# The softmax product moved from VectorE to GpSimd, in both layers of a cross-attention pair

## The chip, the cores and the metric

The kernel runs on the 8 cores of one Trainium2 chip. Each core computes 8 of the 64 batch rows and exchanges nothing with the others. The metric is the device time of the slowest core, in microseconds (us); the time before is the median of 3 runs. A core has TensorE (PE in the profile; PEld is its weight load), VectorE (DVE), ScalarE (ACT), GpSimd (POOL) and the queue SyncE (SP), which issues the transfers.

## What is computed

Two attention layers follow each other on x [64, 128, 128], with a context of 77 rows. Both have 16 heads of 64 columns. Cut to what matters here:

```python
# layer 0 (grouped heads, rotary embedding)
q = rope(rmsnorm(x) @ Wq); k, v = rope(kv @ Wk), kv @ Wv
scores = q @ k.T / 8 + mask                 # [16 heads, 128, 77] for each batch row
attn = softmax(scores) @ v                  # max, exp, sum, divide
x1 = x + attn @ Wo; x1 = x1 + silu-gated MLP(rmsnorm(x1))
# layer 1 (relative positions and segments)
scores = ((q + cb) @ k.T + rel_shift((q + pb) @ r.T) + segments) / 8 - 1e30 * mask
attn = softmax(scores) @ v
y = layernorm(attn @ Wo + x1); out = layernorm(MLP(y) + y)
```

## The kernel before

Everything is written out by hand: each engine has its own list of instructions, in an order that is fixed in its `step0` and `step1`, and engines meet at semaphores. The main loop counts steps from -3 to 18. In step t, `step0(t)` does layer 0 and `step1(t - 9)` layer 1, so layer 0 runs first for all 8 batch rows and layer 1 starts at step 8. One step finishes a softmax for the next batch row (f = t + 1) while it takes the row before (m = t) through the values, the output projection and the MLP. Layer 0 also prepares the query of row t + 2.

The scores of one row are one tile P of 128 partitions by 16 heads times 77 columns. All work on it goes in two halves of 8 heads (616 columns). For each half:

- VectorE adds the mask (L1059) or the position terms T (L1194) to the scores in PSUM, and takes the maximum (L1062, L1198) into MX;
- GpSimd subtracts MX (`centre`, L1375); ScalarE takes the exponential (`exps`, L819);
- VectorE sums (L1068) and inverts (L1070) into RS, and multiplies P by it (L1072); these three are `normalise`;
- TensorE transposes P (`transpose_probs`, L433), ScalarE moves the result into PT (L773), and TensorE multiplies it by the values (L439 in layer 0, L568 in layer 1).

Other instructions that the prediction speaks of:

- GpSimd, layer 0: `rope_cos` (L1381, the cosine product of the next query into T), and `rope_keys` (L1392 to L1396, which ends in the rotated keys KA); `mask_table` (L1428, L1432), once each on the 128x1232 tile WM.
- VectorE, layer 0: `rope_sin` (L1080, L1081), and `rope` (L1092), which adds the cosine and sine products. TensorE transposes the sum (L412) and the keys (L405), both ahead of the next scores (L422).
- GpSimd, layer 1, behind `centre`: `masked_positions` (L1446, BD), `segments` (L1440, T), the two reciprocal roots of the layer norms (L1450), and a bias (L1455).
- VectorE, layer 1, behind `normalise`: the attention residual (L1218), statistics and centred rows of both norms (L1227 to L1236), `add_positions` (L1183, which needs BD and T), the normed rows (L1251), and then the MLP residual of the next step (L1214). TensorE's transpose L585 waits for L1214. In TensorE's list behind L585 stand half of the next values and the second half of the scores (L545), which the next second `centre` needs.

Of the kernel before, what the change touches and what calls it, by code (L numbers as in the profile page):

```python
# [107 lines left out]
def build(nc, d, out):  # L108
    with ExitStack() as ctx:
# [939 lines left out]
        def _(dve):  # L1049
# [14 lines left out]
            def normalise(f, k, s, RS):  # L1064
                h = slice(8 * k, 8 * k + 8)
                dve.wait_ge(s["p_ready"], 2 * f + k + 1)
                at_least(dve, s["p_normed"], 2 * f)
                nc.vector.tensor_reduce(RS[:, h], P[:, h, :], AX.X, ALU.add).then_inc(s["sum_ready"], 1)  # L1068
                dve.wait_ge(s["sum_ready"], 2 * f + k + 1)
                nc.vector.reciprocal(RS[:, h], RS[:, h]).then_inc(s["sum_inv"], 1)  # L1070
                dve.wait_ge(s["sum_inv"], 2 * f + k + 1)
                nc.vector.tensor_tensor(P[:, h, :], P[:, h, :], bcast_last(RS[:, h], C), ALU.mult).then_inc(s["p_normed"], 1)  # L1072

            def rope_sin(f):
                dve.wait_ge(a["q_out"], 2 * (f + 1))
# [296 lines left out]
        def _(pool):  # L1372
            def centre(f, k, s, MX):
                pool.wait_ge(s["s_max"], 2 * f + k + 1)
                nc.gpsimd.tensor_tensor(P[:, 8 * k:8 * k + 8, :], P[:, 8 * k:8 * k + 8, :],  # L1375
                                        bcast_last(MX[:, 8 * k:8 * k + 8], C), ALU.subtract).then_inc(s["s_centred"], 1)

            def rope_cos(f):
                pool.wait_ge(a["q_out"], 2 * (f + 1))
                at_least(pool, a["qt_ready"], 2 * f)  # L1380
                nc.gpsimd.tensor_tensor(QA[:, :, :], QE[:, :].rearrange("p (n d) -> p n d", d=D), bcast_mid(rope_q[:, 0:D], NH),  # L1381
                                        ALU.mult).then_inc(a["q_cos"], 1)
# [74 lines left out]
            def step0(t_):  # L1457
                p = t_ % 2
                if active(t_ - 1):
                    rstd_mlp(t_ - 1)  # L1460
                if active(t_ + 1):
                    centre(t_ + 1, 0, a, MX0)
                if active(t_ + 3) and t_ > -1:
                    split_low(t_ + 3, 1 - p)
                if active(t_ + 1):
                    centre(t_ + 1, 1, a, MX0)
                if t_ == -1:
                    split_low(t_ + 3, 1 - p)
                if active(t_ + 3) and t_ > FIRST_STEP + 1:
                    rstd_x(t_ + 3, 1 - p)  # L1470
                if active(t_ + 2) and t_ + 2 > 0:
                    rope_cos(t_ + 2)
                if active(t_ + 2):
                    rope_keys(t_ + 2)
                if t_ == FIRST_STEP + 1:
                    split_low(t_ + 3, 1 - p)
                    rstd_x(t_ + 3, 1 - p)
                if t_ == -1:
                    bias_columns()
                if t_ == 4:  # L1480
                    mask_table()
                if t_ == 5:
                    mask_table_again()

            def step1(s):
                p = s % 2
                if active(s + 1):
                    centre(s + 1, 0, e, MX1)
                if active(s + 1):
                    centre(s + 1, 1, e, MX1)  # L1490
                if s + 2 == 0 or GB <= s + 2 < B:
                    masked_positions(s + 2, p)
                if active(s + 2):
                    segments(s + 2)
                if active(s):
                    rstd1(0, s)
                if active(s - 2):
                    rstd1(1, s - 2)
                if active(s):
                    residual_bias(s, p)  # L1500
                if 0 < s + 3 < GB:
                    masked_positions(s + 3, 1 - p)
# [73 lines left out]
```

## Time and profile before

| what | us |
|---|---|
| time, median of 3 runs | 351.93 (350.57 to 356.66) |
| span of the profiled execution, slowest core | 350.7 |
| spans of the 8 cores | 344.7 to 350.9 |
| busy: TensorE / VectorE / ScalarE / GpSimd | 298.4 / 263.6 / 173.0 / 167.7 |

The span runs from the first to the last instruction of a core. The profiled execution lies 1.2 us under the median of the timed runs. A timeline row gives the start, the duration, the engine, the line and the tiles; what stands in brackets at its end is the idle time of the engine before it and what ended that time. A duration holds any time in which the instruction was held up after it had begun.

### The profile page before, as it was taken

How to read it: one execution, taken by the hardware profiler on the slowest of the kernel's cores; microseconds unless marked ns; L12 is line 12 of the kernel's file. 1: busy time of each engine (PE TensorE's matmuls, PEld its weight loads, DVE VectorE, ACT ScalarE, POOL GpSimd, SP SyncE). 2: the span in 40 equal slices, each digit the busy share in tenths (PEclk: the TensorE clock that was granted, in tenths of full speed). 3: DMA queues.
4: the chain of work that ended last, by engine and by line, in shares of the span. 5: the costliest groups of instructions: out<-in, count | busy, mean ns of one | idle time of the engine just before them, and what ended most of it. 6: DMA issues, size and time to landing. Idle time of an engine off the chain costs nothing.

```text
span 350.7 us, 5864 instructions; the slowest of 8 cores (344.7 to 350.9 us)
## 1 busy us (share of the span) xinstructions
PE 298.4 (85%) x2048; PEld 257.6 (73%) x2048; DVE 263.6 (75%) x440; ACT 173.0 (49%) x370; POOL 167.7 (48%) x147
## 2 busy tenths in 40 slices
PE   0787988889898987949988997999999889898973
PEld 0575766758694966929886896888998779788863
DVE  2799397989998697996635779693675885979854
ACT  3467777666643453632424114453466357544641
POOL 0749192837364291671104407253314775759221
PEclk9987799999996998997999899899999999999998
DMA  6997010101044000000555300213450113000000
GB/s 144 257 289 202 1 31 2 32 0 33 2 189 91 10 2 7 2 0 9 203 204 199 97 5 0 101 65 138 185 190 27 48 60 109 0 9 1 9 8 22
DMA packets 14932, 26.20 MB, mean 75 GB/s; under 512 B 5507, under 2 KB 10680, under 8 KB 14776
## 3 DMA queue, kind: packets, MB, share of 16 engines
q1 hardware_dynamic: 14904, 25.84, 22.9%
q8 instruction: 16, 0.26, 0.3%
q14 instruction: 12, 0.10, 0.1%
HBM read 16.54 MB, written 9.29 MB: 74 GB/s over the span
## 4 chain that ended last, share of the span: by engine, by line
PE 41%; DVE 25%; issue 17%; POOL 12%; ACT 2%; DMA 2%; DVEq 0%; SPq 0%; POOLq 0%
PE ps L513 6%; PE ps L422 5%; PE ps L496 4%; PE ps L545 4%; DVE RS L1068 4%; POOL BD L1446 4%; PE ps L433 3%; DVE P L1072 3%; POOL rs L1450 3%; POOL P L1375 3%; PE ps L439 3%; PE ps L465 3%; DVE QB L1080 2%; POOL T L1440 2%; PE ps L412 2%
## 5 line engine op out<-in xcount | busy, mean ns | idle before, releaser
L1375 POOL TENSOR_TENSOR P<-P,MX 128x616 f32<-128x616 f32 x32 | 39.7, 1242 | 91.6 <-DVE MX L1198 52.3
L773 ACT COPY PT<-ps 77x512 f32<-77x512 f32 x64 | 34.2, 585 | 37.5 <-PE ps L433 37.5
L433 PE MATMUL ps<-ident,P 128*77 128x128 f32 x256 | 36.7, 291 | 17.6 <-DVE P L1072 17.3
L1072 DVE TENSOR_TENSOR P<-P,RS 128x616 f32<-128x616 f32 x32 | 48.7, 1522 | 1.1
L433 PEld LDWEIGHTS ps<-ident,P 128*77 128x77 f32 x256 | 29.7, 154 | 22.8 <-DVE P L1072 22.5
L819 ACT ACTIVATE P<-P 128x616 f32<-128x616 f32 x32 | 23.0, 718 | 12.8 <-POOL P L1375 12.8
L782 ACT COPY AT<-ps 128x512 f32<-128x512 f32 x32 | 18.8, 588 | 21.2 <-PE ps L568 13.1
L1194 DVE TENSOR_TENSOR P<-ps,T 128x616 f32<-128x616 f32 x16 | 12.7, 795 | 21.1 <-PE ps L545 21.1
L1416 POOL TENSOR_TENSOR rs<-ms,halfneg 128x1 f32<-128x1 f32 x8 | 4.8, 600 | 48.9 <-DVE ms L1115 48.9
L1068 DVE TENSOR_REDUCE RS<-P 128x8 f32<-128x616 f32 x32 | 25.0, 783 | 1.1 <-ACT P L819 1.1
L1446 POOL TENSOR_TENSOR BD<-BD,WM 128x1232 f32<-128x1232 f32 x8 | 23.4, 2925 | 1.3 <-DMA BD<-bd_scratch 1.3
L1450 POOL TENSOR_TENSOR rs<-ve,halfneg 128x1 f32<-128x1 f32 x16 | 13.3, 842 | 18.4 <-DVE ve L1234 18.4
L422 PE MATMUL ps<-KT,QT 128*128 128x154 f32 x128 | 20.9, 317 | 0.8 <-ACT KT L790 0.8
L412 PEld LDWEIGHTS ps<-ident,T 128*128 128x128 f32 x64 | 9.0, 172 | 16.9 <-DVE T L1092 13.7
L1440 POOL TENSOR_TENSOR T<-segf,DS 128x1232 f32<-128x1232 f32 x8 | 20.4, 2544 | 2.0 <-DVE QT L1208 2.0
L1059 DVE TENSOR_TENSOR P<-ps,MK 128x616 f32<-128x616 f32 x16 | 12.7, 796 | 11.3 <-PE ps L422 11.2
L422 PEld LDWEIGHTS ps<-KT,QT 128*128 128x128 f32 x128 | 19.2, 208 | 1.7 <-ACT KT L790 1.5
L885 ACT COPY ev<-ps 128x432 f32<-128x432 f32 x16 | 8.2, 520 | 23.3 <-PE ps L513 20.4
L496 PE MATMUL ps<-x1T,wq 128*128 128x128 f32 x128 | 19.2, 314 | 0.6 <-DVE HT L1101 0.6
L439 PE MATMUL ps<-PT,VA 77*64 77x512 f32 x64 | 19.1, 724 | 0.0
L496 PEld LDWEIGHTS ps<-x1T,wq 128*128 128x128 f32 x128 | 18.2, 227 | 1.2 <-DVE HT L1101 0.9
L412 PE MATMUL ps<-ident,T 128*128 128x128 f32 x64 | 11.4, 335 | 9.0 <-DVE T L1092 9.0
(158 smaller groups left out, 770.8 us busy)
## 6 DMA issues: line engine op xcount, KB each, us to landing
bd_scratch<-ev SPq DMA_DIRECT2D x32, 216.0 KB, 2.5
BD<-bd_scratch SPq DMA_DIRECT2D x8, 848.5 KB, 5.5
w_scratch<-BD SPq DMA_DIRECT2D x1, 1648.0 KB, 7.3
wo<-in_wo_dram SPq DMA_DIRECT2D x2, 512.0 KB, 8.1
WM<-w_scratch SPq DMA_DIRECT2D x1, 616.0 KB, 4.9
P<-in_wq_dram SPq DMA_DIRECT2D x2, 256.0 KB, 5.0
XT<-in_xT_dram SPq DMA_DIRECT2D x8, 64.0 KB
XC<-in_x_dram SPq DMA_DIRECT2D x8, 64.0 KB
```

Source lines behind the costliest of these rows:

```text
L412: mm = nc.tensor.transpose(ps[:, 6 + k, (c % 4) * S:(c % 4 + 1) * S], QA[:, 2 * c:2 * c + 2, :].rearrange("q u d -> q (u d)"), ident[:, :])
L422: mm = nc.tensor.matmul(ps[:, S_BANKS[2 * k + i // 2], (i % 2) * 2 * C:(i % 2 + 1) * 2 * C], QT0[:, 4 * k + i, :], KT0[:, k, :, :].rearran ...
L433: mm = nc.tensor.transpose(ps[0:C, S_BANKS[n], (slot % 4) * S:(slot % 4 + 1) * S], P[:, slot, :], ident[:, :])
L439: mm = nc.tensor.matmul(ps[half(u), k, :], VA0[p][:, 2 * k + u, :], PT[:, 8 * k + u:8 * k + 8:2, :], start=True, stop=True)
L496: mm = nc.tensor.matmul(ps[:, banks[k], i * S:(i + 1) * S], t["wq1"][:, c * 128:(c + 1) * 128], x1T[:, b, :], start=True, stop=True)
L773: nc.scalar.copy(PT[:, 4 * n:4 * n + 4, :], ps[0:C, S_BANKS[n], :].rearrange("c (n q) -> c n q", n=4)).then_inc(s["pt_out"], 1)
L1068: nc.vector.tensor_reduce(RS[:, h], P[:, h, :], AX.X, ALU.add).then_inc(s["sum_ready"], 1)
L1072: nc.vector.tensor_tensor(P[:, h, :], P[:, h, :], bcast_last(RS[:, h], C), ALU.mult).then_inc(s["p_normed"], 1)
L1375: nc.gpsimd.tensor_tensor(P[:, 8 * k:8 * k + 8, :], P[:, 8 * k:8 * k + 8, :], bcast_last(MX[:, 8 * k:8 * k + 8], C), ALU.subtract).then_in ...
L1440: nc.gpsimd.tensor_tensor(T[:, :, :], bcast_mid(seg[:, :], NH), bcast_last(DS[:, :], C), ALU.mult).then_inc(e["t_seg"], 1)
L1446: nc.gpsimd.tensor_tensor(BD[p][:, :, 0:C], BD[p][:, :, 0:C], WM[:, :, :], ALU.add).then_inc(e["bd_masked"], 1)
L1450: nc.gpsimd.tensor_tensor(rs[:, k, :], ve[:, k, :], halfneg[:, 0:1], ALU.pow).then_inc(e[f"rstd{k + 1}"], 1)
```

## The change

`normalise` on VectorE ends with the reciprocal. Its third instruction, the product of P with the broadcast reciprocal sums, becomes `weigh` on GpSimd, for both halves, in both layers. In GpSimd's list the two `weigh` of a row stand one behind the other: in layer 0 behind `centre`, `split_low` and `rstd_x` and ahead of `rope_cos`; in layer 1 behind both `centre` and ahead of `masked_positions` and `segments`. VectorE no longer waits for the reciprocal, and may overwrite a half of RS when GpSimd is through with it.

```diff
             def normalise(f, k, s, RS):
                 h = slice(8 * k, 8 * k + 8)
                 dve.wait_ge(s["p_ready"], 2 * f + k + 1)
-                at_least(dve, s["p_normed"], 2 * f)
+                at_least(dve, s["p_normed"], 2 * f - 1 + k)
                 nc.vector.tensor_reduce(RS[:, h], P[:, h, :], AX.X, ALU.add).then_inc(s["sum_ready"], 1)
                 dve.wait_ge(s["sum_ready"], 2 * f + k + 1)
                 nc.vector.reciprocal(RS[:, h], RS[:, h]).then_inc(s["sum_inv"], 1)
-                dve.wait_ge(s["sum_inv"], 2 * f + k + 1)
-                nc.vector.tensor_tensor(P[:, h, :], P[:, h, :], bcast_last(RS[:, h], C), ALU.mult).then_inc(s["p_normed"], 1)
...
+            def weigh(f, k, s, RS):
+                h = slice(8 * k, 8 * k + 8)
+                pool.wait_ge(s["sum_inv"], 2 * f + k + 1)
+                nc.gpsimd.tensor_tensor(P[:, h, :], P[:, h, :], bcast_last(RS[:, h], C), ALU.mult).then_inc(s["p_normed"], 1)
...
                 if active(t_ + 3) and t_ > FIRST_STEP + 1:
                     rstd_x(t_ + 3, 1 - p)
+                if active(t_ + 1):
+                    weigh(t_ + 1, 0, a, RS0)
+                    weigh(t_ + 1, 1, a, RS0)
                 if active(t_ + 2) and t_ + 2 > 0:
                     rope_cos(t_ + 2)
...
                 if active(s + 1):
                     centre(s + 1, 1, e, MX1)
+                if active(s + 1):
+                    weigh(s + 1, 0, e, RS1)
+                    weigh(s + 1, 1, e, RS1)
                 if s + 2 == 0 or GB <= s + 2 < B:
                     masked_positions(s + 2, p)
```

In layer 1, one of the later steps on GpSimd, before (the two `centre`, BD, T, the two roots, the bias):

```order
L1375 TENSOR_TENSOR P<-P,MX 128x616 x2
L1446 TENSOR_TENSOR BD<-BD,WM 128x16x77
L1440 TENSOR_TENSOR T<-segf,DS 128x1232
L1450 TENSOR_TENSOR rs<-ve,halfneg 128x1 x2
L1455 TENSOR_TENSOR QT<-HN,rows 128x128
```

The same step on GpSimd after (the line numbers have moved by -2 or +3):

```order
L1373 TENSOR_TENSOR P<-P,MX 128x616 x2
L1379 TENSOR_TENSOR P<-P,RS 128x616 x2
L1449 TENSOR_TENSOR BD<-BD,WM 128x16x77
L1443 TENSOR_TENSOR T<-segf,DS 128x1232
L1453 TENSOR_TENSOR rs<-ve,halfneg 128x1 x2
L1458 TENSOR_TENSOR QT<-HN,rows 128x128
```

Both products stand ahead of BD, T and the roots.

In layer 0, an ordinary step on GpSimd before:

```order
L1375 TENSOR_TENSOR P<-P,MX 128x616
L1402 TENSOR_TENSOR rstd<-ms,halfneg 128x2
L1381 TENSOR_TENSOR T<-QE,rope_q 128x1024
L1392 TENSOR_TENSOR KA<-KS,rope_k 77x256
L1393 TENSOR_TENSOR KR<-KS,rope_k 77x4x32
L1394 TENSOR_TENSOR KR<-KS,rope_k 77x4x32
L1396 TENSOR_TENSOR KA<-KA,KR 77x256
```

The same step on GpSimd after:

```order
L1373 TENSOR_TENSOR P<-P,MX 128x616
L1405 TENSOR_TENSOR rstd<-ms,halfneg 128x2
L1379 TENSOR_TENSOR P<-P,RS 128x616 x2
L1384 TENSOR_TENSOR T<-QE,rope_q 128x1024
L1395 TENSOR_TENSOR KA<-KS,rope_k 77x256
L1396 TENSOR_TENSOR KR<-KS,rope_k 77x4x32
L1397 TENSOR_TENSOR KR<-KS,rope_k 77x4x32
L1399 TENSOR_TENSOR KA<-KA,KR 77x256
```

The query's cosine product and the keys are now behind both products. TensorE's, ScalarE's and SyncE's lists are unchanged.

## Rows read from the trace of the kernel before

**Rows 1.** The page: busy time, granted clock in 40 slices, chain that ended last.

```profile
PE 298.4 (85%) x2048; PEld 257.6 (73%) x2048; DVE 263.6 (75%) x440; ACT 173.0 (49%) x370; POOL 167.7 (48%) x147
...
PEclk9987799999996998997999899899999999999998
...
PE 41%; DVE 25%; issue 17%; POOL 12%; ACT 2%; DMA 2%; DVEq 0%; SPq 0%; POOLq 0%
```

**Rows 2.** Who waited for whom: us in total, times, longest.

```profile
PE ps L433 <- DVE P L1072: 17.5, 18, 2.1
```

**Rows 3.** The product on VectorE: the page's group, and its durations.

```profile
L1072 DVE TENSOR_TENSOR P<-P,RS 128x616 f32<-128x616 f32 x32 | 48.7, 1522 | 1.1
...
L1072 DVE TENSOR_TENSOR P<-P,RS x32: 799/1093/2803, 27.9 to 332.8; 128x616 f32<-128x616 f32 x32
```

**Rows 4.** Timeline of GpSimd, layer 1, later steps: start, duration.

```profile
283.41 1.22 POOL L1375 TENSOR_TENSOR P<-P,MX 128x616 f32<-128x616 f32 x1 [1.94 <-DVE MX L1198]
284.58 3.13 POOL L1446 TENSOR_TENSOR BD<-BD,WM 128x1232 f32<-128x1232 f32 x1
287.67 2.82 POOL L1440 TENSOR_TENSOR T<-segf,DS 128x1232 f32<-128x1232 f32 x1
...
300.13 1.22 POOL L1375 TENSOR_TENSOR P<-P,MX 128x616 f32<-128x616 f32 x1 [3.86 <-DVE MX L1198]
...
314.93 1.22 POOL L1375 TENSOR_TENSOR P<-P,MX 128x616 f32<-128x616 f32 x1 [1.94 <-DVE MX L1198]
```

**Rows 5.** Timeline of VectorE, the same stretch of layer 1.

```profile
284.30 0.98 DVE L1072 TENSOR_TENSOR P<-P,RS 128x616 f32<-128x616 f32 x1
...
286.53 1.84 DVE L1072 TENSOR_TENSOR P<-P,RS 128x616 f32<-128x616 f32 x1
...
289.48 1.43 DVE L1236 SCALAR_TENSOR_TENSOR QT<-QT,mv,rows 128x128 f32<-128x128 f32 x2
290.83 1.43 DVE L1183 TENSOR_TENSOR T<-T,BD 128x1232 f32<-128x1232 f32 x1
```

**Rows 6.** Timeline of TensorE, layer 1.

```profile
310.31 0.30 PE L585 MATMUL ps<-ident,HN 128*128 128x128 f32 x1 [0.28 <-DVE QT L1214]
```

**Rows 7.** Timeline of TensorE and VectorE, earlier steps of layer 1.

```profile
216.18 1.10 PE L433 MATMUL ps<-ident,P 128*77 128x128 f32 x8 [2.15 <-DVE P L1072]
...
252.66 2.41 DVE L1072 TENSOR_TENSOR P<-P,RS 128x616 f32<-128x616 f32 x1
```

**Rows 8.** Timeline of GpSimd, an ordinary step of layer 0.

```profile
84.56 2.38 POOL L1381 TENSOR_TENSOR T<-QE,rope_q 128x1024 f32<-128x1024 f32 x1
...
89.08 1.16 POOL L1396 TENSOR_TENSOR KA<-KA,KR 77x256 f32<-77x256 f32 x1
```

**Rows 9.** Timeline of VectorE, the same step of layer 0.

```profile
84.79 2.80 DVE L1072 TENSOR_TENSOR P<-P,RS 128x616 f32<-128x616 f32 x1
...
91.43 1.23 DVE L1092 TENSOR_TENSOR T<-T,QB 128x1024 f32<-128x1024 f32 x1
```

**Rows 10.** Timeline of TensorE, the same step of layer 0.

```profile
90.74 1.94 PE L439 MATMUL ps<-PT,VA 77*64 77x512 f32 x8
...
93.64 0.30 PE L405 MATMUL ps<-ident,KA 77*128 77x77 f32 x2
```

**Rows 11.** Timeline of TensorE, the next step of layer 0.

```profile
108.07 1.53 PE L433 MATMUL ps<-ident,P 128*77 128x128 f32 x8 [0.97 <-DVE P L1072]
109.53 3.68 PE L439 MATMUL ps<-PT,VA 77*64 77x512 f32 x8
113.14 1.97 PE L412 MATMUL ps<-ident,T 128*128 128x128 f32 x8
```

**Rows 12.** Stretches: us, busy by engine, granted TensorE clock (1.00 is 2.4 GHz).

```profile
109.00:111.00 2.00, 2.00 (x7) 0.75 (x8) 1.97 (x4) 0.94 (x2) 0.00 (x0) 0.50 0.72 152
```

**Rows 13.** Timeline of VectorE and GpSimd around the first mask table; TensorE behind it.

```profile
128.94 3.42 DVE L1080 TENSOR_TENSOR QB<-QE,rope_q 128x512 f32<-128x512 f32 x1
132.28 0.68 DVE L1081 TENSOR_TENSOR QB<-QE,rope_q 128x512 f32<-128x512 f32 x1
...
129.56 2.24 POOL L1428 TENSOR_TENSOR WM<-WM,WC 128x1232 f32<-128x1232 f32 x1
...
134.28 1.09 PE L412 MATMUL ps<-ident,T 128*128 128x128 f32 x8 [2.24 <-DVE T L1092]
```

## Prediction

> **What bounds the kernel now.** I read the page first, then the chain of waits, then the timelines of all engines for one step of each kind. The page shows no single bound: TensorE is busy 85% of the span and VectorE 75%, and the chain that ended last runs over TensorE 41%, VectorE 25% and GpSimd 12%, with 17% in which nothing shown was waited for [rows 1]. So the question is not whether VectorE gets lighter, but which engine's list ends last in each kind of step.
>
> The product that moves costs VectorE 48.7 us in 32 instructions of 1.52 us on average, but 0.80 us at best and 2.80 at worst [rows 3]. The difference is GpSimd. In layer 0 the product at 84.79 takes 2.80 us [rows 9] because GpSimd's cosine product runs from 84.56 to 86.94 [rows 8]. At 128.94 a VectorE product takes 3.42 us where its twin takes 0.68, while GpSimd works on the keys and the mask table [rows 13]. A VectorE instruction with two operands in SBUF and a GpSimd instruction thus exclude each other, and it works in both directions: T on GpSimd takes 2.82 us [rows 4], where BD had ended at 287.71 and VectorE's waiting product ended only at 288.37 [rows 5]. The waiting VectorE product went first, and T began its work after it. I use that as the order of service: one waiting VectorE instruction gets in between two of GpSimd.
>
> TensorE waits for the product 18 times, 17.5 us in total [rows 2]. That is the prize.
>
> **The price of the product on GpSimd.** The nearest row is `centre`, the same tile, shape and broadcast with a subtraction: 1.22 us [rows 4]. Other rows bound it for a multiplication or another broadcast: 2.24 x 616/1232 = 1.12 [rows 13] and 2.38 x 616/1024 = 1.43 [rows 8]. I take 1.22. It is 0.42 more than VectorE's best, and less than VectorE's mean.
>
> The trace says 1.22 against 0.80, a ratio of 1.5 for this very shape. The Trainium skill (GPSIMD Engine Reference, Engine selection) advises VectorE for elementwise work and calls GpSimd about 2 times slower for two inputs; by that a product would cost 1.60. It is a rival below, worked out from the 0.80.
>
> **Layer 1, the three ordinary late steps.** A step lasts from one second `centre` to the next: 300.13 to 314.93 is 14.8 us [rows 4]. The loop is: second `centre`, BD, T, `add_positions`, both normed rows, the residual L1214, TensorE's L585, which waited 0.28 us for just that [rows 6], half of the values, the scores, `add_max`, `centre`. GpSimd's list is on the path, so the two products are paid there. Worked out on the step at 283.41:
> - `centre` ends at 284.63. The first product runs at once, 1.22. The second needs the second sum: VectorE's old second product began at 286.53, as soon as its reciprocal was there [rows 5], so GpSimd's begins at about 286.6 and ends at 287.8. Before, BD began at 284.6. Delay: 3.2.
> - BD and T took 5.86 us together (284.63 to 290.49) [rows 4], with two VectorE products let in, about 0.68 each (0.65 from 287.71 to 288.37, 0.65 from 284.63 to 285.28) [rows 5]. These are gone: -1.4. The two centred rows L1236, which now wait only until T had ended and then kept `add_positions` back by 0.34 (290.49 to 290.83) [rows 5], get in earlier, between GpSimd's instructions: +0.5 there, -0.34 behind T.
> - Sum: 3.2 - 1.4 + 0.5 - 0.3 = **+2.0 us** for each of three such steps, **+6.0**. TensorE has no slack, since L585 waits already. It will idle there: L568 ends about 0.6 earlier, because the second product ends at 287.8 where VectorE's ended at 288.37.
>
> **Layer 1, the rest.** The step from 283.41 to 300.13 also holds key projections on TensorE and lasts 16.7; those 1.9 us cover most of the 2.0, and I take +0.3. The last softmax has no BD or T behind it; its two products end about 0.45 later: **+0.45**. In the first step TensorE waited 2.15 us, to 216.18 [rows 7], for a product held up by T. On GpSimd it stands ahead of T and ends near 215.35: **-0.8**. The product at 252.66 took 2.41 us, held up likewise [rows 7]; it now ends near 253.9, and TensorE, free at 254.35, gains **-0.75**. Between them TensorE's position products fill the time, and nothing changes. Layer 1: 6.0 + 0.3 + 0.45 - 1.55 = **+5.2**.
>
> **Layer 0, the ordinary steps (three).** At 84.8 GpSimd starts the first product and ends it at 86.0; the second sum is there at 85.95, since VectorE is no longer held for 2.80 us. VectorE's first sine product gets in (0.65), the second product ends at 87.9, the second sine product gets in, the cosine product ends at 90.9, the first key product gets in (0.7), and `rope` ends at 92.85. Now it ends at 92.66 [rows 9]: +0.2. So VectorE's 3.5 us of lifted stalls come back as waiting for the cosine. The keys come late: KA was ready at 90.24 [rows 8] and used at 93.64 [rows 10]; now about 94.7. That delays L405 by about 1.1 and the scores behind it by 0.85. In the step before I get +0.7 less 0.2 for an earlier start, in the one before that -0.3, as wgu's scaling stands between. Sum of the three: **+1.05**.
>
> **Layer 0, where TensorE or the mask table set the end.** Behind the pair at 108.07 TensorE runs at 0.50 of its clock [rows 12] and L412 follows L439 without a wait [rows 11]; the second product would end at 106.3, so L433 starts 1.77 earlier and L412 and L405 about **-1.65**. The first softmax is alike, with 0.6 to gain: **-0.6**. The mask table (2.24 us) now stands behind two more products, and the sine product no longer meets it: `rope` ends 2.0 earlier, L412 had waited 2.24 us for it [rows 13], L405 bounds the gain at **-1.5**. The second mask table likewise, with VectorE's splitting of weights between: **-1.0** (-1.4 to +0.5). The last softmax of layer 0 lies beside position products: 0. Layer 0: 1.05 - 1.65 - 0.6 - 1.5 - 1.0 = **-3.7**.
>
> **The clock.** Queues alone give 5.2 - 3.7 = +1.5. But TensorE's idle time gathers in one place: in layer 1 between L568 and L585 it becomes about 2.0 + 0.6 + 0.3 = 2.9 us, and in layer 0 some 2 us ahead of L412. Before, the waits of 2.15 and 2.24 us [rows 7, 13] were each followed by matmuls at half clock. Such a stretch costs 3.68 - 1.94 = 1.74 us on eight L439 [rows 11, 10]. Up to five steps are newly exposed (three in layer 1, two in layer 0), and some of the low stretches that the page's clock line shows [rows 1] may go. I take a net of one: **+1.7**. SyncE's transfers of position rows are issued long before they are needed and hide as before.
>
> Sum: 350.7 + 1.5 + 1.7 = 353.9 for the profiled execution, which lies 1.2 under the median; against the median 351.93 + 3.2 = 355.1. The unknown price of the product (1.12 to 1.43) weighs on some 8 steps with two products each: -1.6 to +3.4.
>
> **Rivals.**
> - A, the forecast: the sum above, 355. Chance 0.42.
> - B, the clock falls at every new gap. Mechanism: L585 and L412 come behind more than 2 us of idle TensorE, and the matmuls behind them, all on the path, run at 1.2 GHz. Five steps at 1.74 and none given back: 351.93 + 1.5 + 8.7 = 362. It decides the sign by the 2% bound (359.0) from the fourth such step on. For it: both waits above 2 us cited. Against it: waits near 1 us before L433 brought none in the late steps. Chance 0.22.
> - C, better filled TensorE: the gaps before L433 are gone, and with them the low stretches in slices 4 and 5, 13 and 26 of the clock line (three, -5.2) [rows 1], the rest as summed: 351.93 + 1.5 - 5.2 = 348. For it: L433 no longer waits for held-up products. Against: the idle time is moved, not removed. Chance 0.2.
> - D, GpSimd keeps the port between its instructions. The sine products then wait for the cosine product, and `rope` ends 0.7 later than I have it, in six steps: +4.2, 359. Against: the product at 286.53 got in. Chance 0.08. By the Trainium skill (SBUF — State Buffer, SBUF: two separate sides) the one that starts first holds the shared ports for its whole instruction and the other blocks fully. Rows 13 agree: by this rule the sum stays as it is, since D turns on who is next when both wait.
> - E, the product costs 1.60: 0.38 x 2 in 8 steps is +6.1, 361. Against it stands the `centre` row. Chance 0.03.
> - F, something else, either side: 0.05. That the change does nothing is excluded: the products stand in GpSimd's list.
>
> **Chances and range.** Of A to F, slower by over 2% (above 359.0) holds B, E, half of D and a little of A: 0.28. Faster by over 2% (below 344.9) needs C with cheap products: 0.03. Within 2%, about what a measurement here tells from no change: 0.69. The range must hold A, C and most of B: 347.5 to 362.5.
>
> **What would show it.** Product on GpSimd near 1.22; VectorE's busy time down by about 48.7 and more, GpSimd's up by 39. In layer 1 ordinary steps from second `centre` to second `centre` of 16.8 us, with TensorE idle 2 to 3 us before L585. In layer 0 `rope` waiting for the cosine product, within 0.5 us of the old end, and L405 late. Low-clock stretches counted. It is wrong if steps of layer 1 stay at 14.8, if the queue on GpSimd is not what L585 waits for, or if the clock behaves otherwise than a net of one stretch.

## The result, and the profile after

The changed kernel took 356.69 us (median of 18 executions, 354.3 to 364.34) against 354.08 us of the kernel before on the same chip: the ratio is 1.0088, 95% interval 1.0059 to 1.0117. That is slower by 0.9%; the forecast was 355.1 against 351.93, a ratio of 1.009, with a range of 347.5 to 362.5. In some executions of every kernel one die is granted a lower clock, and the medians here take these in while the ratios leave them out, so go by the ratios. The profiled execution has a span of 354.8 us on its slowest core; the longest span before was 350.9, 3.9 less (the page before gives 350.7). The mean span of the eight cores rose from 348.0 to 350.9 us, and their mean granted clock fell from 0.952 to 0.938.

The page of the changed kernel: busy time, granted clock, the chain, and the group of the moved product.

```profile
PE 301.4 (85%) x2048; PEld 264.3 (74%) x2048; DVE 235.6 (66%) x408; ACT 173.2 (49%) x370; POOL 203.8 (57%) x179
...
PEclk9969696989999898989999899999999699989898
...
PE 39%; POOL 26%; DVE 18%; issue 10%; ACT 3%; DMA 2%; SPq 1%; DVEq 0%; POOLq 0%
...
L1379 POOL TENSOR_TENSOR P<-P,RS 128x616 f32<-128x616 f32 x32 | 41.4, 1301 | 15.7 <-DVE RS L1070 15.6
```

Against [rows 1], GpSimd's share of the chain rose from 12% to 26%, and more slices show a lowered clock. VectorE's busy time fell by 28.0 us only, where it had spent 48.7 on the product [rows 3]. So 20.7 us came back as longer VectorE instructions. The waits show who is late now (total us, times, longest):

```profile
DVE T L1181 <- POOL T L1443: 14.5, 7, 2.2
PE ps L412 <- DVE T L1090: 13.9, 8, 3.1
DVE T L1090 <- POOL T L1384: 12.1, 5, 2.8
PE ps L585 <- DVE QT L1212: 8.8, 4, 2.7
...
PE ps L433 <- POOL P L1379: 4.2, 10, 0.8
```

The prize of [rows 2] was won: TensorE's wait for the product fell from 17.5 to 4.2 us. It was paid out again one link further on: VectorE waits for GpSimd's two T, and TensorE waits for VectorE's results behind them, at L412 and L585.

**Layer 1, a late ordinary step.** Timeline of GpSimd, VectorE and TensorE in the changed kernel (start, duration, engine, line, what it does, in brackets the idle time before it and who ended it):

```profile
298.73 1.22 POOL L1373 TENSOR_TENSOR P<-P,MX 128x616 f32<-128x616 f32 x1 [1.95 <-DVE MX L1196]
299.90 1.22 POOL L1379 TENSOR_TENSOR P<-P,RS 128x616 f32<-128x616 f32 x1
301.84 1.22 POOL L1379 TENSOR_TENSOR P<-P,RS 128x616 f32<-128x616 f32 x1 [0.72 <-DVE RS L1070]
302.82 2.96 DVE L1234 SCALAR_TENSOR_TENSOR QT<-QT,mv,rows 128x128 f32<-128x128 f32 x2
303.01 2.63 POOL L1449 TENSOR_TENSOR BD<-BD,WM 128x1232 f32<-128x1232 f32 x1
305.60 2.31 POOL L1443 TENSOR_TENSOR T<-segf,DS 128x1232 f32<-128x1232 f32 x1
...
307.95 1.44 DVE L1181 TENSOR_TENSOR T<-T,BD 128x1232 f32<-128x1232 f32 x1 [2.16 <-POOL T L1443]
310.71 0.30 PE L585 MATMUL ps<-ident,HN 128*128 128x128 f32 x1 [2.73 <-DVE QT L1212]
314.02 1.82 PE L594 MATMUL ps<-HNT,w 128*128 128x128 f32 x8
315.57 1.22 POOL L1373 TENSOR_TENSOR P<-P,MX 128x616 f32<-128x616 f32 x1 [2.18 <-DVE MX L1196]
```

The product takes 1.22 us, like `centre`. BD had begun right behind the second `centre` [rows 4]; now it begins 3.1 us after it (299.90 to 303.01). `add_positions` (L1181) is held by T, and TensorE stands idle for 2.73 us ahead of L585 where it had waited 0.28 [rows 6]. The step from 298.73 to 315.57 lasts 16.84 us, where it had lasted 14.8 [rows 4]. L594 then takes 1.82 us, since TensorE is granted half its clock.

**Layer 0, the step that [rows 11] show**, now:

```profile
106.23 2.85 POOL L1379 TENSOR_TENSOR P<-P,RS 128x616 f32<-128x616 f32 x2 [0.24 <-DVE RS L1070]
107.93 1.71 DVE L1079 TENSOR_TENSOR QB<-QE,rope_q 128x512 f32<-128x512 f32 x1
108.12 2.12 PE L433 MATMUL ps<-ident,P 128*77 128x128 f32 x16
109.05 2.82 POOL L1384 TENSOR_TENSOR T<-QE,rope_q 128x1024 f32<-128x1024 f32 x1
110.17 1.94 PE L439 MATMUL ps<-PT,VA 77*64 77x512 f32 x8
111.97 1.66 DVE L1090 TENSOR_TENSOR T<-T,QB 128x1024 f32<-128x1024 f32 x1 [2.33 <-POOL T L1384]
113.68 1.63 PE L412 MATMUL ps<-ident,T 128*128 128x128 f32 x8 [1.58 <-DVE T L1090]
```

L433 waits for nothing, and L439 takes 1.94 us, not 3.68. But the cosine product starts behind both products, `rope` (L1090) waits 2.33 us for it, and L412, which had followed without a wait, waits 1.58.

**Where the time lies.** The table gives the lengths of steps, each from one second `centre` to the next, in us, worked out from the starts in GpSimd's timelines. The first two columns are of the slowest core, from which all rows in this text are taken unless another core is named. The next two give the mean of the eight cores of the same execution, with the shortest and the longest. The last two are the means in two of the experiments below (3 and 10).

| step | before | after | before, 8 cores | after, 8 cores | BD ahead | BD ahead, fillers |
|---|---|---|---|---|---|---|
| layer 0: first softmax | 20.40 | 20.80 | 20.39 (20.18 to 21.16) | 19.98 (19.56 to 20.82) | 19.79 | 20.99 |
| ordinary 1 | 18.53 | 20.69 | 19.58 (18.53 to 22.22) | 19.86 (18.95 to 21.34) | 20.02 | 18.49 |
| ordinary 2 | 17.95 | 18.60 | 17.95 (17.94 to 17.95) | 19.51 (17.95 to 20.99) | 19.07 | 17.98 |
| ordinary 3 | 18.30 | 18.17 | 18.29 (18.28 to 18.30) | 18.17 (18.17 to 18.18) | 18.18 | 18.17 |
| behind [rows 11] | 21.00 | 19.19 | 19.35 (18.35 to 21.02) | 19.17 (18.25 to 19.89) | 19.23 | 18.25 |
| first mask table | 22.13 | 19.74 | 21.79 (20.50 to 22.14) | 19.55 (19.18 to 19.74) | 19.58 | 19.46 |
| second mask table | 21.79 | 20.72 | 22.39 (21.75 to 23.37) | 20.86 (20.63 to 21.48) | 20.91 | 20.63 |
| last softmax, end of layer 0 | 45.28 | 46.94 | 44.83 (43.64 to 46.69) | 44.77 (43.12 to 46.94) | 44.67 | 45.56 |
| layer 1: first | 17.13 | 14.01 | 15.54 (14.84 to 17.13) | 14.01 (14.01 to 14.02) | 14.01 | 14.01 |
| second | 22.87 | 22.89 | 22.87 (22.87 to 22.88) | 22.89 (22.88 to 22.89) | 22.89 | 22.89 |
| third (product at 252.66) | 17.63 | 16.74 | 17.63 (17.63 to 17.64) | 16.74 (16.73 to 16.75) | 16.74 | 16.74 |
| ordinary | 14.81 | 17.61 | 14.80 (14.79 to 14.81) | 17.39 (16.91 to 17.62) | 14.07 | 14.05 |
| with key projections | 16.72 | 17.10 | 16.73 (16.72 to 16.73) | 17.08 (16.68 to 17.28) | 16.08 | 16.08 |
| ordinary | 14.80 | 16.84 | 14.80 (14.79 to 14.81) | 16.84 (16.82 to 16.89) | 14.06 | 14.05 |
| ordinary | 14.81 | 17.44 | 14.81 (14.80 to 14.81) | 17.45 (17.33 to 17.54) | 14.06 | 14.13 |

On the slowest core layer 0 gives 0.5 us in all, and layer 1 takes 4.5 with what follows its last step. Over the eight cores layer 0 gives 2.7 us, the time up to its first second `centre` another 0.2, and layer 1 takes 5.8. These are the figures to go by, since in layer 0 the cores differ more among themselves than before and after do. The kernel before took 18.5 us for "ordinary 1" on five cores and 20.8 to 22.2 on three, and 21.0 us for the step of [rows 11] on three cores and 18.4 on five. In the ordinary steps of layer 1 its cores agree within 0.02 us, and those of the changed kernel within about 0.7.

Three changes on the slowest core are not of the queues. In "ordinary 1" TensorE waits 2.03 us for `rope` and then runs at half clock (timeline, and a stretch: us, busy PE, PEld, DVE, ACT, POOL, granted clock, DMA share, GB/s):

```profile
56.58 1.97 PE L412 MATMUL ps<-ident,T 128*128 128x128 f32 x8 [2.03 <-DVE T L1090]
```

```profile
58.00:62.00 4.00, 4.00 (x18) 3.76 (x17) 1.07 (x2) 3.27 (x8) 1.15 (x2) 0.50 0.01 4
...
218.00:222.00 4.00, 4.00 (x41) 3.37 (x36) 3.88 (x3) 1.75 (x3) 1.49 (x1) 1.00 0.09 18
```

The wait is the same on all eight cores (2.02 or 2.03 us), and the clock is not: L412 takes 1.09 us on four of them. In the kernel before, three cores had L412 at 1.97 us in this step with no wait ahead of it. Core 2 of the changed kernel, then core 1 of the kernel before:

```profile
55.56 1.09 PE L412 MATMUL ps<-ident,T 128*128 128x128 f32 x8 [2.02 <-DVE T L1090]
```

```profile
57.16 1.97 PE L412 MATMUL ps<-ident,T 128*128 128x128 f32 x8
```

At the end of layer 0 the down projection L476 waits for VectorE's HT. Before, it waited 2.21 us and kept the clock:

```profile
197.93 1.16 PE L476 MATMUL ps<-HT,wd 128*128 128x128 f32 x8 [2.21 <-DVE HT L1101]
```

After, it waited 2.61 us and took 1.85 us, and TensorE ran at half clock (0.50 from 196 to 198):

```profile
195.72 1.85 PE L476 MATMUL ps<-HT,wd 128*128 128x128 f32 x8 [2.61 <-DVE HT L1099]
```

This is that core's and not the change's: on the other cores L476 waited up to 2.17 us before and up to 2.08 after, one of them in each kernel had it slow (1.63 and 1.58 us), and the mean length of the step stayed (44.83 and 44.77).

And in the first step of layer 1 the wait of 2.15 us [rows 7] is down to 0.84, and the low stretch behind it is gone (the row 218 to 222 above). Before:

```profile
218.00:222.00 4.00, 4.00 (x32) 3.69 (x33) 3.49 (x4) 0.58 (x1) 0.90 (x2) 0.50 0.15 35
```

After:

```profile
214.76 1.10 PE L433 MATMUL ps<-ident,P 128*77 128x128 f32 x8 [0.84 <-POOL P L1379]
```

Before, this wait too was 2.15 us on all eight cores; the step behind it took 17.13 us on this one and 14.84 to 15.75 on the others, and after it takes 14.01 on all.

### The profile page after: what moved, and what is told of

The parts are those of the page before. It is cut to its first block, busy times and chain, and to the rows that moved or that the text cites. A ratio compares the mean times of both kernels' runs of the same rounds, so it can differ in the third digit from the quotient of the medians.

```text
span 354.8 us, 5864 instructions; the slowest of 8 cores (348.5 to 354.8 us)
## 1 busy us (share of the span) xinstructions
PE 301.4 (85%) x2048; PEld 264.3 (74%) x2048; DVE 235.6 (66%) x408; ACT 173.2 (49%) x370; POOL 203.8 (57%) x179
## 4 chain that ended last, share of the span: by engine, by line
PE 39%; POOL 26%; DVE 18%; issue 10%; ACT 3%; DMA 2%; SPq 1%; DVEq 0%; POOLq 0%
POOL P L1379 7%; PE ps L545 5%; PE ps L422 5%; PE ps L513 5%; PE ps L496 5%; POOL T L1384 5%; POOL T L1443 3%; POOL P L1373 3%; POOL BD L1449 3%; PE ps L355 3%; POOL rs L1453 2%; PE ps L412 2%; DVE T L1090 2%; DVE RS L1068 2%; PE ps L568 2%
## 5 line engine op out<-in xcount | busy, mean ns | idle before, releaser
L1379 POOL TENSOR_TENSOR P<-P,RS 128x616 f32<-128x616 f32 x32 | 41.4, 1301 | 15.7 <-DVE RS L1070 15.6
L433 PE MATMUL ps<-ident,P 128*77 128x128 f32 x256 | 33.6, 277 | 4.4 <-POOL P L1379 4.2
L433 PEld LDWEIGHTS ps<-ident,P 128*77 128x77 f32 x256 | 28.2, 147 | 7.8 <-POOL P L1379 7.2
L1181 DVE TENSOR_TENSOR T<-T,BD 128x1232 f32<-128x1232 f32 x8 | 16.3, 2034 | 14.5 <-POOL T L1443 14.5
L412 PEld LDWEIGHTS ps<-ident,T 128*128 128x128 f32 x64 | 9.2, 173 | 20.4 <-DVE T L1090 20.4
L1192 DVE TENSOR_TENSOR P<-ps,T 128x616 f32<-128x616 f32 x16 | 12.7, 795 | 16.9 <-PE ps L545 16.8
L422 PE MATMUL ps<-KT,QT 128*128 128x154 f32 x128 | 23.0, 339 | 0.9 <-ACT KT L790 0.9
L412 PE MATMUL ps<-ident,T 128*128 128x128 f32 x64 | 11.7, 343 | 13.9 <-DVE T L1090 13.9
L1059 DVE TENSOR_TENSOR P<-ps,MK 128x616 f32<-128x616 f32 x16 | 12.7, 797 | 14.7 <-PE ps L422 14.5
L422 PEld LDWEIGHTS ps<-KT,QT 128*128 128x128 f32 x128 | 21.3, 226 | 1.6 <-ACT KT L790 1.1
L1449 POOL TENSOR_TENSOR BD<-BD,WM 128x1232 f32<-128x1232 f32 x8 | 20.9, 2609 | 2.1 <-DMA BD<-bd_scratch 2.1
L1090 DVE TENSOR_TENSOR T<-T,QB 128x1024 f32<-128x1024 f32 x8 | 12.2, 1520 | 12.2 <-POOL T L1384 12.1
L1384 POOL TENSOR_TENSOR T<-QE,rope_q 128x1024 f32<-128x1024 f32 x7 | 19.2, 2747 | 0.0
L1443 POOL TENSOR_TENSOR T<-segf,DS 128x1232 f32<-128x1232 f32 x8 | 18.4, 2296 | 0.0
L885 ACT COPY ev<-ps 128x432 f32<-128x432 f32 x16 | 8.2, 520 | 20.5 <-PE ps L513 17.5
```

What stands on the lines that cost most here:

```text
L412: mm = nc.tensor.transpose(ps[:, 6 + k, (c % 4) * S:(c % 4 + 1) * S], QA[:, 2 * c:2 * c + 2, :].rearrange("q u d -> q (u d)"), ident[:, :])
L422: mm = nc.tensor.matmul(ps[:, S_BANKS[2 * k + i // 2], (i % 2) * 2 * C:(i % 2 + 1) * 2 * C], QT0[:, 4 * k + i, :], KT0[:, k, :, :].rearran ...
L433: mm = nc.tensor.transpose(ps[0:C, S_BANKS[n], (slot % 4) * S:(slot % 4 + 1) * S], P[:, slot, :], ident[:, :])
L1379: nc.gpsimd.tensor_tensor(P[:, h, :], P[:, h, :], bcast_last(RS[:, h], C), ALU.mult).then_inc(s["p_normed"], 1)
L1443: nc.gpsimd.tensor_tensor(T[:, :, :], bcast_mid(seg[:, :], NH), bcast_last(DS[:, :], C), ALU.mult).then_inc(e["t_seg"], 1)
L1449: nc.gpsimd.tensor_tensor(BD[p][:, :, 0:C], BD[p][:, :, 0:C], WM[:, :, :], ALU.add).then_inc(e["bd_masked"], 1)
```

## The experiments

Ten kernels, each timed in five rounds against the kernel before. "After" is the changed kernel.

**1 and 2. One layer alone.** The calls of `weigh` in the other layer are taken out, and that layer's product is back on VectorE:

```diff
@@ GpSimd, step of the other layer
-                    weigh(t_ + 1, 0, a, RS0)
-                    weigh(t_ + 1, 1, a, RS0)
@@ VectorE, normalise
+                if s is not <the layer kept on GpSimd>:
+                    dve.wait_ge(s["sum_inv"], 2 * f + k + 1)
+                    nc.vector.tensor_tensor(P[:, h, :], P[:, h, :], bcast_last(RS[:, h], C), ALU.mult).then_inc(s["p_normed"], 1)
```

Layer 0 alone on GpSimd:

> The product runs on GpSimd in layer 0 alone; layer 1 as before. Theory (two opposite effects): layer 0 gains where TensorE or the mask table set the end and loses a little in the ordinary steps. From the two traces the steps of layer 0 up to the last softmax moved by -2.2 us, so the kernel should be 1 to 4 us faster than before (ratio 0.99 to 0.997), with step lengths in layer 1 of 14.8 and 16.7 us as before. Rival (the move costs everywhere, since GpSimd is the slower engine): ratio at or above 1.00.

Measured: 349.43 us, ratio 0.9884 (0.9834 to 0.9934), faster by 1.2%, a little more than expected. Layer 1's ordinary steps are as before.

Layer 1 alone on GpSimd:

> The product runs on GpSimd in layer 1 alone; layer 0 as before. Theory: the three ordinary late steps grow from 14.8 to between 16.8 and 17.6 us, the first step of layer 1 loses its wait of 2.15 us on TensorE, and the kernel is 3 to 6 us slower than before (ratio 1.009 to 1.017). Rival (the loss is shared by both layers): ratio 1.004 or less.

Measured: 358.48 us, ratio 1.0131 (1.0065 to 1.0197), slower by 1.3%. Its late ordinary steps last 17.03, 16.88 and 17.31 us.

The two effects of opposite sign are real, each by itself. Added up they make 1.0015 and not 1.0088. The three intervals together leave room for that difference. The mean spans of the profiled executions moved by -3.7 and +4.7 us, together +1.0 against +2.9, and no single step holds the rest.

**3. GpSimd's BD ahead of the centres**, product on GpSimd in both layers:

```diff
+                early = GB <= s + 2 < B
+                if early and s % 2 == 1:
+                    masked_positions(s + 2, p)
                 if active(s + 1):
                     centre(s + 1, 0, e, MX1)
+                if early and s % 2 == 0:
+                    masked_positions(s + 2, p)
                 if active(s + 1):
                     centre(s + 1, 1, e, MX1)
...
-                if s + 2 == 0 or GB <= s + 2 < B:
+                if s + 2 == 0:
                     masked_positions(s + 2, p)
```

> The changed kernel with one thing moved: the GpSimd instruction BD (masked positions, 2.6 us) of the later steps stands ahead of the first centre (odd steps) or between the two (even steps), where GpSimd is idle for 2 to 4.6 us, and no longer behind the two products. Theory (GpSimd's list is what the late steps of layer 1 wait for): the ordinary steps fall from 16.8 to 17.6 us to about 14.3 to 15, TensorE's wait of 2.7 us before L585 goes, and the kernel is 6 to 9 us faster than the changed one, that is 3 to 6 us faster than before. Rival (TensorE's slower clock or its own list sets these steps): they stay above 16 us.

Measured: 346.12 us, ratio 0.9775 (0.9721 to 0.9828). It beats both kernels, by more than was expected. Its timeline in a late step of layer 1:

```profile
303.16 2.65 POOL L1449 TENSOR_TENSOR BD<-BD,WM 128x1232 f32<-128x1232 f32 x1
...
308.33 1.22 POOL L1373 TENSOR_TENSOR P<-P,MX 128x616 f32<-128x616 f32 x1 [1.35 <-DVE MX L1196]
...
311.44 1.21 POOL L1379 TENSOR_TENSOR P<-P,RS 128x616 f32<-128x616 f32 x1 [0.72 <-DVE RS L1070]
312.61 2.32 POOL L1443 TENSOR_TENSOR T<-segf,DS 128x1232 f32<-128x1232 f32 x1
317.75 0.30 PE L585 MATMUL ps<-ident,HN 128*128 128x128 f32 x1 [0.16 <-DVE QT L1212]
```

BD now fills time in which GpSimd waited for the scores, T follows the second product at once, and L585 waits 0.16 us. The ordinary steps last 14.05 us, shorter than in the kernel before by 0.75. T still stands behind both products. So it was BD behind the products that lengthened these steps.

**4. The same edit in the kernel before**, product on VectorE. It asks whether GpSimd's list alone had set those steps, as the prediction took it.

> The kernel before (product on VectorE in both layers) with BD alone moved ahead of the centre instructions as in bd_ahead. Theory (in the late steps of layer 1 GpSimd's list between second centre and L585 was already the bound before the change): the ordinary steps fall from 14.8 to 14.0 to 14.5 us, so 1.5 to 2.5 us in all, ratio 0.993 to 0.996; the product on GpSimd is then worth more than it costs, since bd_ahead was at 0.9775. Rival (BD ahead explains all of bd_ahead's gain, the product nothing): ratio 0.98 or less.

Measured: 354.29 us, ratio 1.0014 (0.9973 to 1.0055): nothing. The ordinary steps last 14.84 us, not 14.0 to 14.5. The theory behind the expectation fell. The timeline:

```profile
272.04 2.27 POOL L1440 TENSOR_TENSOR T<-segf,DS 128x1232 f32<-128x1232 f32 x1 [1.02 <-DVE QT L1208]
272.93 2.03 DVE L1072 TENSOR_TENSOR P<-P,RS 128x616 f32<-128x616 f32 x1
275.01 1.10 PE L433 MATMUL ps<-ident,P 128*77 128x128 f32 x8 [1.29 <-DVE P L1072]
275.95 2.05 PE L545 MATMUL ps<-KT,QT1b 128*128 128x154 f32 x8
277.93 1.97 PE L568 MATMUL ps<-PT,QB 77*64 77x128 f32 x32
279.82 0.33 PE L585 MATMUL ps<-ident,HN 128*128 128x128 f32 x1
```

With BD out of the way T starts early, at 272.04, and holds up VectorE's second product, which takes 2.03 us (1.84 when BD held it up [rows 5]). TensorE gets it at 275.01, and from there L433, L545, L568 and L585 follow each other without a gap. So the kernel before has two paths of nearly the same length through a step: GpSimd's BD and T to `add_positions`, and VectorE's second product to TensorE's list, which was through 0.28 us before the first path let L585 go [rows 6]. Moving BD shortens the first, the product on GpSimd the second; only both together bring 14.05.

**5. BD ahead, product on GpSimd in layer 0 alone.**

> The product on GpSimd in layer 0 only, and BD ahead. Theory: the gains of l0_only (0.988) and of BD ahead add up, ratio 0.981 to 0.985; against bd_ahead (0.9775) what is missing is the first steps of layer 1, where the product on GpSimd saves TensorE's wait of 2.15 us and the low stretch behind it (17.1 against 14.0 us) and 0.9 us in the step of 17.6. Rival (with BD out of the way the product costs the same on either engine): same as bd_ahead.

Measured: 352.81 us, ratio 0.9906 (0.9867 to 0.9945), less than expected, and not told apart from experiment 1 (0.9884). Layer 1's ordinary steps are 14.85, 14.84 and 14.84. The expectation fell. The result agrees with experiment 4: BD ahead is worth nothing while layer 1's product stays on VectorE.

**6 and 7. Fillers ahead of L585**, to tell the clock from the queues: matmuls of the identity with itself into a free bank of PSUM.

```diff
+                if s in (3, 5, 6):
+                    fill(18)      # and 10 in the second kernel
                 if active(s - 1) and s < B:
                     transpose_normed1(s - 1)
```

> The changed kernel with 18 matmuls of 128x128 that nobody reads, into a free PSUM bank, in TensorE's list ahead of L585 in three ordinary late steps of layer 1, where TensorE idles 2.7 us. Extra work only; outputs as before. Theory (a gap of this length is followed by matmuls at half clock): the low stretches behind the three L585 go, and the three steps, 17.6, 16.8 and 17.4 us in the changed kernel, all take 16.8, together -1.5 us. Rival (the clock falls whatever TensorE does in the gap, or the filler delays L585): the low stretches stay and the three steps take as long or longer.

Measured with 18: 362.42 us, ratio 1.0108 (1.0065 to 1.0151). They ended too late (the profile lists each filler as two):

```profile
271.98 4.29 PE L675 MATMUL ps<-ident 128*128 128x128 f32 x36
276.10 0.27 PE L585 MATMUL ps<-ident,HN 128*128 128x128 f32 x1
...
278.92 1.14 PE L594 MATMUL ps<-HNT,w 128*128 128x128 f32 x8
```

L594 takes 1.14 us, so the clock was full, but L585 follows the fillers without a wait, and those steps last 17.89 us, 1.2 more than with ten fillers (below). The expected 16.8 was missed, as the rival had it: the filler delays L585.

> As fill_gap with 10 matmuls for 18. In fill_gap the filler took 4.2 us and ended 1.3 us behind the moment at which L585 could have begun, and no low stretch followed. Theory: 10 take 2.3 us, end before that moment, the clock stays at 1.00 behind L585, and the three ordinary steps take 16.6 each (17.9 in fill_gap; 17.6, 16.8 and 17.4 in the changed kernel), together about 2 us less than in the changed kernel, which 5 rounds can hardly tell but the profile can. Rival (the clock only held because the filler was long): low stretches again.

Measured with 10: 354.29 us, ratio 0.9998 (0.9953 to 1.0042), 0.9% under the changed kernel. Its timeline, then its two windows of late steps, and the first of them in the changed kernel:

```profile
270.78 2.50 PE L675 MATMUL ps<-ident 128*128 128x128 f32 x20
273.57 0.30 PE L585 MATMUL ps<-ident,HN 128*128 128x128 f32 x1 [0.29 <-DVE QT L1218]
```

```profile
260.00:300.00 40.00, 37.29 (x298) 34.41 (x298) 28.95 (x63) 21.15 (x47) 28.36 (x22) 1.00 0.15 48
300.00:340.00 40.00, 37.00 (x311) 33.68 (x309) 24.90 (x55) 17.01 (x36) 24.74 (x21) 1.00 0.02 6
```

```profile
260.00:300.00 40.00, 35.63 (x264) 33.05 (x264) 26.04 (x52) 20.52 (x47) 25.27 (x20) 0.91 0.15 48
```

The clock is 1.00 in both, where the changed kernel has 0.91 in both, and the ordinary steps last 16.70, 16.72 and 16.72 us. That separates the two: the queue costs 1.9 us a step, half clock another 0.9, 0.1 and 0.7. Together that is 1.7 us, half of the 0.9%; where the rest lies was not traced.

**8. Cosine product between the two products**, on top of experiment 3:

```diff
                     weigh(t_ + 1, 0, a, RS0)
-                    weigh(t_ + 1, 1, a, RS0)
                 if active(t_ + 2) and t_ + 2 > 0:
                     rope_cos(t_ + 2)
+                if active(t_ + 1):
+                    weigh(t_ + 1, 1, a, RS0)
```

> bd_ahead with the cosine product of the next query between the two products of layer 0 on GpSimd, and not behind both. Theory (in the ordinary steps of layer 0 TensorE waits 1.4 to 2.0 us before L412 for rope, which waits for the cosine product): rope ends about 1.2 us earlier, the second product 2.4 us later, TensorE waits there for part of it, and a step gains 0.3 to 0.8 us; five such steps, 1.5 to 4 us under bd_ahead (ratio 0.967 to 0.974). Rival (the second transposes of P then wait as long as L412 did): same as bd_ahead.

Only one of its eight executions can be set beside the others, so there is no ratio; it took 357.74 us, against 344.66 to 346.12 of experiment 3. The expectation fell. On core 6 (span 352.0 us, where core 6 of experiment 3 has 338.5):

```profile
93.28 2.80 POOL L1384 TENSOR_TENSOR T<-QE,rope_q 128x1024 f32<-128x1024 f32 x1
96.05 1.66 POOL L1379 TENSOR_TENSOR P<-P,RS 128x616 f32<-128x616 f32 x1
97.76 1.10 PE L433 MATMUL ps<-ident,P 128*77 128x128 f32 x8 [1.81 <-POOL P L1379]
```

TensorE waits for the second product again, behind a T of 2.80 us: the wait of the kernel before [rows 11], on another engine. On this core "ordinary 2", the step of [rows 11] and that of the first mask table last 21.76, 21.81 and 23.20 us (17.97, 19.21 and 19.75 in experiment 3). How much of it is wait and how much half clock is not shown.

**9 and 10. Fillers in layer 0**, six of them ahead of the query transposes L412, in five steps:

```diff
+                if 0 <= t < 5:
+                    fill0(6)
                 if active(t + 1):
                     transpose_q(t + 1, 0)
```

On the changed kernel:

> The changed kernel with six filler matmuls of 128x128 on TensorE ahead of the query transposes L412 in five steps of layer 0; nothing else is changed. Its first ordinary step of layer 0 was 2.16 us longer than before, with half clock from 56 to 62 behind a wait of 2.03 us. If that half clock is the cause, the step falls back to about 18.5 to 19, layer 0 as a whole gets 2 to 5 us shorter, and the ratio to the kernel before is 0.995 to 1.003 in place of 1.009. Rival: the step is long because the keys come late in GpSimd's list; then it stays at 20 to 20.7 and the ratio at 1.005 to 1.012.

Measured: 354.80 us, ratio 1.0011 (0.9975 to 1.0048), as expected. Ordinary 1 to 3 last 18.48, 17.96 and 18.18 us, and on all eight cores 18.48 to 18.50, 17.96 to 18.05 and 18.17 to 18.21.

On the kernel of experiment 3:

> The fastest version so far (BD ahead of the centres, product on GpSimd in both layers) with six filler matmuls of 128x128 on TensorE ahead of the query transposes L412 in five steps of layer 0; they write a bank that L412 overwrites, so the result is unchanged. Its waits there were 0.79 to 2.02 us, and half clock followed in four of the steps (56 to 62, 78 to 84, 135 to 138, 156 to 160). Six fillers take about 1.4 us at full clock (18 took 4.29). If the idle time in layer 0 is what brings the half clock there, those stretches vanish, TensorE's waits at L412 fall below 0.7 us, and the time falls by 2 to 5 us against the version without fillers: ratio to the kernel before 0.965 to 0.973. Rival: the waits of 0.5 to 0.6 us of L433 for GpSimd's product, or the ones at the scores, bring it too, or the fillers end later than T and cost what they save: 0.975 to 0.985.

Measured: 342.71 us, ratio 0.9699 (0.9665 to 0.9732), as expected, and the fastest of all; its interval just overlaps that of experiment 3. The stretch from 58 to 62 in experiment 3:

```profile
58.00:62.00 4.00, 4.00 (x17) 4.00 (x17) 0.20 (x1) 2.52 (x6) 0.28 (x1) 0.50 0.00 0
```

and with fillers, then the wait that is left of 2.02 us:

```profile
58.00:62.00 4.00, 3.74 (x29) 3.50 (x27) 1.72 (x3) 3.65 (x10) 0.52 (x1) 1.00 0.00 0
```

```profile
55.34 1.09 PE L412 MATMUL ps<-ident,T 128*128 128x128 f32 x8 [0.50 <-DVE T L1096]
```

29 matmuls run there in place of 17. "Ordinary 1" lasts 18.48 to 18.50 us on all eight cores, where it had lasted 19.02 to 21.43 in experiment 3. So what it had lost was half clock and not late keys. Not all of it arrives. On the slowest core the end of layer 0 grows to 48.90 us, where L476 waits 3.29 us and the clock is 0.50 from 192 to 196; over the eight cores it grows by 0.9 us and the first softmax by 1.2. No filler was tried at L476.

## Why the prediction was right, and where its steps were off

The terms, with what the profiled executions show, in us, on the slowest core and in the mean of the eight:

| term | forecast | slowest core | mean of 8 |
|---|---|---|---|
| three late ordinary steps of layer 1 | +6.0 | +7.5 | +7.3 |
| step with key projections | +0.3 | +0.4 | +0.35 |
| behind the last softmax | +0.45 | +0.6 | +0.6 |
| first step of layer 1 | -0.8 | -3.1 | -1.5 |
| product at 252.66 | -0.75 | -0.9 | -0.9 |
| layer 0, ordinary | +1.05 | +2.7 | +1.7 |
| first softmax | -0.6 | +0.4 | -0.4 |
| behind 108.07 | -1.65 | -1.8 | -0.2 |
| mask tables | -1.5, -1.0 | -2.4, -1.1 | -2.2, -1.5 |
| last softmax of layer 0 | 0 | +1.7 | -0.1 |
| up to the first second `centre` | 0 | -0.1 | -0.2 |
| clock | +1.7 | in the rows above | in the rows above |
| sum | +3.2 | +3.9 | +2.9 |

**Price of the product: right.** 1.22 us undisturbed; 41.4 us in all, 1.30 on average, as a sine product of VectorE gets in between in layer 0. By the Trainium skill (GPSIMD Engine Reference, Engine selection) GpSimd is about 2 times slower for two inputs. Here it was 1.22 to 0.80, 1.5 times, and rival E with its 1.60 is refuted. The factor depends on the instruction: the cosine product took 2.38 us on GpSimd [rows 8], and the one that the kernel before ran on VectorE (L1086, the same shape) 1.22, 1.95 times less.

**Layer 1's mechanism and size: right.** +2.0 a step was forecast, and the fillers show +1.9 at full clock. TensorE's idle time ahead of L585 was to be 2 to 3 us and is 2.73. The excess over +6.0 is the clock. BD moved ahead removes the whole cost (experiment 3). One sentence behind the term was half right: that GpSimd's list alone was the path in the kernel before. Experiment 4 shows a second path of nearly the same length, over VectorE's held second product. For this change it made no difference, since it lengthened the first; for the experiments it did.

**Order of service: right.** The two centred rows L1234 got in between GpSimd's instructions, one at a time, which is why two of them take 2.96 us. In layer 0 a sine product went between the two products. Rival D is refuted.

**VectorE's busy time: wrong.** "Down by about 48.7 and more" came out as 28.0. GpSimd's went up by 36.1 where 39 was forecast. The lifted stalls were counted as gone, and the new ones were not: L1234 at 2.96 for two, where the pair L1236 had taken 1.43 [rows 5], or the sine product L1079 at 1.71 where one had taken 0.68 [rows 13]. The sum of the steps does not rest on this figure.

**Layer 0, ordinary steps: mis-sized, twice.** The queue was to cost +1.05 by late keys. At full clock (the steps of experiments 9 and 10, together 54.6 us against 54.8 of those cores of the kernel before that kept their clock) it costs nothing. In ordinary 3, L405 comes 11.43 us behind the second `centre` (85.62 to 97.05) where it had come 11.17 behind it (82.47 to 93.64): 0.26 later, not 1.1. What the three did lose, 2.7 us on the slowest core and 1.7 in the mean, is half clock, and it goes when TensorE's wait ahead of L412 is filled.

**The first softmax: not settled.** Its step changed by -0.4 in the mean and by +0.4 on the slowest core, but over the kernels in which it is scheduled alike it lasts 19.16 to 21.97 us on their slowest cores, so a term of this size can't be read there.

**The mask tables: right in mechanism, undersized,** -2.2 and -1.5 in the mean against -1.5 and -1.0. L405 bounds the gain at the first one, as forecast: it waits 0.53 us for the keys.

**Behind the pair at 108.07: right on the core that was read, and by luck.** -1.8 against -1.65 there, but the half clock that this term took back stood on three cores of eight in the kernel before. On the other five the step lasted 18.35 us, and after 18.96 to 19.89 on seven cores. In the mean the term is worth -0.2.

**The last softmax of layer 0: right at 0** in the mean (-0.1). The +1.7 of the slowest core is half clock behind L476, which other cores of either kernel have or lack.

**The clock: right in sign, mis-sized.** Net one stretch (+1.7) was forecast, and the prediction called itself wrong if it was otherwise. An estimate from the means of eight cores, with the kernels with fillers as the measure of full clock: half clock costs 1.1 us before and 2.9 after in the ordinary steps of layer 0 (55.8 and 57.5 against 54.8 and 54.6), after 1.6 in the three late steps (51.7 against 50.0 in experiment 7) and 0.5 in the step with key projections (17.08 against 16.62), and before 0.7 in the first step of layer 1 (15.54 against the 14.84 of cores without it). The net is +3.2, about two stretches; other steps are left out, as no kernel gives their length at full clock or as it cancels. The term of -0.8 for that first step was right for the wait alone. By this estimate the queues together came to about -0.3 where +1.5 was forecast. The total within 0.1% of the forecast ratio is in good part luck: half clock cost 1.5 us more, and the queues 1.8 less.

What misled was one core's trace. The prediction took its low stretches as fixed to steps, and in layer 0 they fall in other steps on other cores. Rival B (five new stretches, 362) is refuted by the time, although half clock does follow newly exposed waits; rival C (three stretches fewer, 348) is refuted, since the mean granted clock fell. In the chances, B, E and half of D already make 0.29, not 0.28.

## What to carry to other kernels

When an instruction moves to the engine next door, price first what stands behind it in that engine's list: here the product itself cost 0.4 us more, and what stood behind the two of them 1.9 us in each late step of layer 1. Then look for something in that list which has its operands early and put it in the time in which the engine waits: BD ahead of the centres turned +0.9% into -2.2%, though by itself, in the kernel before, it was worth nothing. Read more than one core before a low stretch is put down to a step: here the same instructions had it on some cores and not on others. Last, list TensorE's waits, the ones far behind the change too, and try a few idle matmuls in them: six at a time in layer 0 brought 0.8% on either kernel (1.0088 to 1.0011, and 0.9775 to 0.9699).

## What the runs showed of the hardware

- Half clock follows some waits of TensorE and not others of nearly the same length: 1.16 us for eight L476 behind a wait of 2.21, 1.85 us behind one of 2.61, and 1.63 us behind one of 2.17 on core 6 of the kernel before; eight L412 took 1.63 us at 113.68 behind a wait of 1.58, and 1.09 at 132.85 behind the same wait, where only the matmuls behind them were slow (L405, 0.43 against 0.30 [rows 10]). On the eight cores of one execution, the wait of 2.02 us ahead of L412 in "ordinary 1" was followed by 1.09 us on four cores and 1.84 to 1.97 on the other four. The length of the wait alone decided neither whether nor when.
- Matmuls whose result nobody reads kept the granted clock up: 0.91 became 1.00 from 260 to 340 us with ten in each of three steps, and the cores, which had differed by up to 2.4 us in "ordinary 1", agreed within 0.02 with six.
- Instructions of VectorE and GpSimd with both operands in SBUF exclude each other one at a time, whichever way the work is placed: the product on VectorE took 2.80 us during a cosine product and 0.80 at best [rows 9, 3], and in the changed kernel VectorE's two centred rows took 2.96 us between GpSimd's instructions, where the pair had taken 1.43 [rows 5]. Off VectorE, the product freed 48.7 us of it, and 20.7 us of that came back in its other instructions.
